# Two layers in one kernel: a new order for the last attention turn, the transposes of y, the stage border and the up maxima

**Profile.** How to read it: one execution, slowest core, us unless ns; L and a number is a source line. 1 busy time by engine, 2 the same in 40 slices (tenths; PEclk the granted TensorE clock), 3 DMA queues, 4 the chain that set the end, 5 groups by cost and what they waited for, 6 DMA issues and landing times. The chain is left out here.

```text
span 2691.4 us, 46057 instructions
## 1 busy us (share of the span) xinstructions
PE 2539.8 (94%) x16219; PEld 2367.6 (88%) x16219; DVE 1798.6 (67%) x2963; ACT 1353.1 (50%) x2358; POOL 461.1 (17%) x741
## 2 busy tenths in 40 slices
PE   5899999989999999999999999999999887998689
PEld 4688889989999999999999999999999765997567
DVE  8777775347767767666677677776666665239864
ACT  5421112345555555555555555555555545347764
POOL 3110100001111111111111111111111165016000
PEclk8899999999999999999999999999999898999889
DMA  7512233452222232222232222232222142112553
GB/s 198 189 63 92 81 102 109 136 160 78 75 76 75 82 102 77 80 81 68 83 112 70 82 73 75 77 108 81 80 69 82 36 135 77 30 34 93 227 153 113
DMA packets 199927, 256.51 MB, mean 95 GB/s; under 512 B 12140, under 2 KB 165740, under 8 KB 199781
## 3 DMA queue, kind: packets, MB, share of 16 engines
q1 hardware_dynamic: 191588, 247.25, 30.8%
q10 hardware_dynamic: 8192, 7.35, 0.8%
HBM read 204.74 MB, written 49.81 MB: 95 GB/s over the span
## 5 line engine op out<-in xcount | busy, mean ns | idle before, releaser
L1400 ACT ACTIVATE p_p<-psum,p_negm 112x751 f32<-112x751 f32 x256 | 224.8, 884 | 314.5 <-DVE p_negm L1505 314.5
L1482 DVE TENSOR_TENSOR p_kt<-psum,p_kt 64x376 fp32r<-64x376 f32 (+1 forms) x256 | 140.1, 547 | 208.1 <-ACT p_kt L1379 206.2
L1296 POOL TENSOR_TENSOR p_hold<-p_rinv 112x1 f32<-112x1 f32 x256 | 49.5, 193 | 1338.8 <-DVE p_rinv L1512 1338.8
L1517 DVE TENSOR_TENSOR p_pt<-psum,p_pt 125x448 fp32r<-125x448 f32 (+1 forms) x384 | 226.9, 618 | 15.4 <-ACT p_pt L1408 11.8
L1297 POOL TENSOR_SCALAR p_p<-p_p,p_rinv 112x751 f32<-112x751 f32 x256 | 234.2, 915 | 0.0
L1505 DVE TENSOR_REDUCE p_negm<-psum 112x1 f32<-112x751 f32 x256 | 227.4, 928 | 9.6 <-issue 4.9
L133 PE MATMUL psum<-kv_wh,p_ch 128*125 128x256 f32 x768 | 223.8, 291 | 0.9 <-DVE p_kt L1482 0.9
L133 PE MATMUL psum<-kv_wh,kv_ch 128*125 128x256 f32 x768 | 219.2, 285 | 3.1 <-DVE p_kt L1482 3.1
L135 PE MATMUL psum<-kv_wh,kv_cl 128*125 128x256 f32 x768 | 215.9, 281 | 0.0
L134 PE MATMUL psum<-kv_wl,p_ch 128*125 128x256 f32 x768 | 215.9, 281 | 0.0
L135 PE MATMUL psum<-kv_wh,p_cl 128*125 128x256 f32 x768 | 215.9, 281 | 0.0
(11 more groups left out here) (296 smaller groups left out, 7493.7 us busy)
## 6 DMA issues: line engine op xcount, KB each, us to landing
kv_land<-in_ctx_t SPq DMA_DIRECT2D x256, 376.0 KB, 3.3
p_q<-scratch_qT SPq DMA_DIRECT2D x64, 224.0 KB, 3.7
p_sq<-in_w_q SPq DMA_DIRECT2D x24, 384.0 KB, 3.6
scratch_wdq<-p_st SPq DMA_DIRECT2D x24, 384.0 KB, 2.6
scratch_upT<-all_y_all SPq DMA_DIRECT2D x10, 896.0 KB, 5.0
kv_wland<-in_wkv SPq DMA_DIRECT2D x8, 1024.0 KB, 8.9
p_ctxn<-in_ctx SPq DMA_DIRECT2D x8, 896.0 KB, 8.6
kv_x<-scratch_x SPq DMA_DIRECT2D x14, 512.0 KB, 3.7
```

Of the source, the lines that this page charges most:

```text
L1400: nc.scalar.activation(p[:, n % 4, 0:MK], psum[0:TT, 2 * i:2 * i + 2, :].rearrange("p a n -> p (a n)")[:, 0:MK], ACT.Exp, bias=negm[:, n % ...
L1482: ins = v.tensor_tensor(kt_[DH:P, 1 - par, 2 * j + e, t0:t1], bank[DH * e:DH * (e + 1), 0:t1 - t0], f(kt_[0:DH, 1 - par, 2 * j + e, t0:t1] ...
L1517: v.tensor_tensor(half_of_p(rows, h, c, 1), turned(rows, c), f(half_of_p(rows, h, c, 0)), ALU.subtract).then_inc(at_done, 1)
```

**Starting point.**

| what | value |
|---|---|
| median of three runs | 2687.4 us |
| profiled execution, its own time | 2693.22 us |
| its span in the trace | 2691.4 us, mean granted TensorE clock 0.974 |
| TensorE busy | 2539.8 us (94%) |
| VectorE busy | 1798.6 us (67%) |
| ScalarE busy | 1353.1 us (50%) |
| GpSimd busy | 461.1 us (17%) |

**Reference program.**

```python
# attention of layer 1
sim  = einsum('bhid,bhjd->bhij', q, k)             # 224 x 751 for each of 8 x 16 heads
out  = einsum('bhij,bhjd->bhid', softmax(sim), v)  # heads are put side by side
out  = layernorm(out @ Wout) * ln_scale + ln_bias
x    = x + tanh(g_xattn[1]) * out
# feed-forward of layer 1
y    = act_qdq(layernorm(x))                       # act_qdq: s = max|y| / 32767, round(y / s) * s
up   = act_qdq(y @ w_up.T)                         # weights were rounded to 4 bits in blocks of 32
gate = act_qdq(y @ w_gate.T)
sig  = round(sigmoid(gate) * 65536) / 65536        # clipped
gate = act_qdq(gate * sig)
o    = act_qdq(gate * up)
x    = x + tanh(g_ffn[1]) * (o @ w_down.T)
```

**Patch.** The scores of head 0 of the last turn (step N, reciprocals M) move into the turn before, and the last turn is put into a new order that has all three T of a head ahead of the W and B steps, one B more and the last P after the last A. In the output loop TensorE turns a tile of y one iteration later, ScalarE and VectorE split rows RA = 3 tiles ahead instead of 2, and for the last tile VectorE scales z instead of GpSimd and the maximum stands after the moments. At the border y is scaled ahead of the first weight's split, chunk 0 in four slices of 448 columns on which TensorE waits singly; VectorE takes the scaling of chunk 1 and the high halves of chunks 1 and 3. In the up tiles the maximum of the tile before stands ahead of the gates.

```diff
-               "S3 R3 G6 T21 T22 W1 G7 W2 A2 T30 G8 T31 T32 W3 G9 A3").split()
-LAST = ("S0 R0 W4 W5 T00 T01 S1 R1 W6 W7 T02 B0 A0 P0 T10 S2 R2 T11 T12 B1 P1 A1 T20 S3 R3 T21 T22 P2 A2 T30 T31 T32 P3 "
-        "A3").split()
+               "S3 R3 G6 T21 T22 W1 G7 W2 A2 T30 N0 G8 T31 T32 M0 W3 G9 A3").split()
+LAST = ("S1 R1 T00 T01 T02 W4 A0 W5 B0 S2 R2 T10 T11 P0 T12 W6 W7 A1 S3 R3 T20 T21 P1 T22 B1 A2 T30 T31 P2 T32 B2 A3 "
+        "P3").split()
...
 # gpsimd, output loop
                     if e >= 2:
                         pool.wait_ge(mv2_ready, e - 1)
+                        if e >= NE:
+                            pool.wait_ge(y_ready, e - 3)
                         moments(mv2, rs2, e - 2, 1e-5, rs2_ready)
-                    if e < NE:
+                    if e < NE - 1:
                         pool.wait_ge(z_ready, e + 1)
                         nc.gpsimd.tensor_tensor(z[:, e % 2, :], z[:, e % 2, :], scale_b[:, :], ALU.mult).then_inc(z_scaled, 1)
...
 # scalar, output loop: z, then
-                    if e >= 3:
-                        k = e - 3
-                        act.wait_ge(tr_ready, k + 1)
-                        nc.scalar.activation(y_all[:, :, P * k:P * (k + 1)],
+                    if 4 <= e < NE:
+                        transposed(e - 4)
...
+                    if e >= NE:
+                        transposed(e - 4)
...
 # vector, output loop
-                        if e + 2 < NE:
-                            split_rows(e + 2)
-                    if e >= 3:
-                        k = e - 3
-                        dve.wait_ge(y_ready, k + 1)
-                        v.tensor_reduce(ymax[0:P, k:k + 1], y[:, k % 2, :], AX.X, ALU.max, apply_absolute_value=True
-                                        ).then_inc(max_done, 1)
+                        if e + RA < NE:
+                            split_rows(e + RA)
+                    if 3 <= e < NE - 1:
+                        top(e - 3)
...
-                        dve.wait_ge(z_scaled, k + 1)
+                        if k < NE - 1:
+                            dve.wait_ge(z_scaled, k + 1)
+                        else:
+                            dve.wait_ge(z_ready, NE)
+                            v.tensor_tensor(z[:, k % 2, :], z[:, k % 2, :], scale_b[:, :], ALU.mult).then_inc(z_last, 1)
+                            dve.wait_ge(z_last, 1)
...
+                    if e >= NE - 1:
+                        top(e - 3)
...
 # tensor, output loop: the product of tile e, then
-                    if e >= 3:
-                        k = e - 3
+                    if e >= 4:
+                        k = e - 4
                         pe.wait_ge(y_ready, k + 1)
...
 # scalar, stage border
-                hi(0, 0, 0)
                 act.wait_ge(y_steps, 4)
-                for c in range(NC):
-
-                    chunk = slice(CH * c, CH * (c + 1))
-                    a(y_all[:, :, chunk], y_all[:, :, chunk], ACT.Copy, bias=MAGIC, scale=iy[:, :]).then_inc(y_scaled, 1)
-                    act.wait_ge(y_scaled, c + 1)
-                    a(yh[:, :, chunk], y_all[:, :, chunk], ACT.Copy, bias=-MAGIC).then_inc(y_hi, 1)
+                for kt in range(KD):
+                    if kt == 2:
+                        hi(0, 0, 0)
+                    y_scale(y_part(0, kt))
+                    y_high(y_part(0, kt), kt + 1)
+                y_scale(y_part(2))
+                y_high(y_part(2), KD + 1)
+                y_scale(y_part(3))
...
 # vector, stage border
-                lo(0, 0)
-                for c in range(NC):
-                    chunk = slice(CH * c, CH * (c + 1))
-                    dve.wait_ge(y_hi, c + 1)
...
+                dve.wait_ge(y_steps, 4)
+                v.tensor_scalar(y_all[y_part(1)], y_all[y_part(1)], iy[:, :], MAGIC, ALU.mult, ALU.add).then_inc(y_scaled_v, 1)
+                for kt in range(KD):
+                    if kt == 2:
+                        lo(0, 0)
+                        dve.wait_ge(y_scaled_v, 1)
+                        y_high(y_part(1), 1)
+                    dve.wait_ge(y_hi, kt + 1)
+                    y_low(y_part(0, kt))
+                y_low(y_part(1))
+                dve.wait_ge(y_hi, KD + 1)
+                y_low(y_part(2))
+                dve.wait_ge(y_scaled, KD + 2)
+                y_high(y_part(3), 2)
+                y_low(y_part(3))
...
 # vector, up tiles
-                    for i, j in enumerate(GATES[n]):
+                    if n:
+                        up_max(n - 1)
+                    for j in GATES[n]:
                         silu(j)
-                        if i == 0 and n:
-                            up_max(n - 1)
-                    if not GATES[n]:
-                        up_max(n - 1)
...
 # tensor, gate tiles
-                    pe.wait_ge(y_lo, c + 1)
+                    pe.wait_ge(y_lo, 1 if first else KD + c)
                     pe.wait_ge(o_read, e * NC + c + 1)
                     for kt in range(KD):
+                        if first and kt:
+                            pe.wait_ge(y_lo, kt + 1)
```

More of the change, by code:

```diff
@@ L1133, in phase_attention @@
         tr_ready, tr_read = s("tr_ready"), s("tr_read")
+        z_last = s("z_last")
         xt, z, y, aland, ah, al = o_xt, o_z, o_y, o_land, o_ah, o_al
@@ L1395, in unit @@
                             project(u, par, int(step[1]))
-                        elif step[0] == "S":
+                        elif step[0] in "SN":
                             for i in range(2):
-                                n = 2 * int(step[1]) + i
+                                n = 2 * int(step[1]) + i + (8 if step[0] == "N" else 0)
                                 act.wait_ge(mx_done, u * 8 + n + 1)
@@ L1422, in _, with transposed @@
                 run(act, unit)
-                for e in range(NE + 3):
-                    if e + 2 < NE:
-                        split_rows(e + 2)
+                def transposed(k):
+                    act.wait_ge(tr_ready, k + 1)
+                    nc.scalar.activation(y_all[:, :, P * k:P * (k + 1)],
+                                         psum[:, 4 + k % 2, 0:KD * P].rearrange("p (k t) -> p k t", k=KD),
+                                         ACT.Copy).then_inc(tr_read, 1)
+                for e in range(NE + 4):
+                    if e + RA < NE:
+                        split_rows(e + RA)
                     if e < NE:
@@ L1431, in _ @@
                                              bias=rs1[:, e % 2, 1:2], scale=rs1[:, e % 2, 0:1]).then_inc(z_ready, 1)
-                    if e >= 3:
-                        k = e - 3
-                        act.wait_ge(tr_ready, k + 1)
-                        nc.scalar.activation(y_all[:, :, P * k:P * (k + 1)],
-                                             psum[:, 4 + k % 2, 0:KD * P].rearrange("p (k t) -> p k t", k=KD),
-                                             ACT.Copy).then_inc(tr_read, 1)
+                    if 4 <= e < NE:
+                        transposed(e - 4)
                     if 2 <= e <= NE + 1:
@@ L1507, in unit @@
                                                 AX.X, ALU.max, negate=True).then_inc(mx_done, 1)
-                        elif step[0] == "R":
+                        elif step[0] in "RM":
                             for i in range(2):
-                                n = 2 * int(step[1]) + i
+                                n = 2 * int(step[1]) + i + (8 if step[0] == "M" else 0)
                                 dve.wait_ge(exp_done, u * 8 + (n + 1 + 2))
@@ L1565, in _, with top @@
                     v.tensor_scalar(tile[:, :], tile[:, :], tg[0:P, 1:2], None, ALU.mult).then_inc(ln_ready, 1)
+                def top(k):
+                    dve.wait_ge(y_ready, k + 1)
+                    v.tensor_reduce(ymax[0:P, k:k + 1], y[:, k % 2, :], AX.X, ALU.max, apply_absolute_value=True
+                                    ).then_inc(max_done, 1)
                 for e in range(NE + 3):
@@ L1589, in _ @@
                         own.wait()
+                        if k == NE - 1:
+                            dve.wait_ge(rs2_ready, k - 1)
                         v.bn_aggr(mv2[:, k % 2, :], st2[:, k % 2, :]).then_inc(mv2_ready, 1)
+                    if e >= NE - 1:
+                        top(e - 3)
             @block.tensor
@@ L1633, in unit @@
                             out_project(e, KI // 2 * half, KI // 2 * (half + 1))
-                        elif step[0] == "S":
+                        elif step[0] in "SN":
                             h = int(step[1])
+                            ahead = 1 if step[0] == "N" else 0
+                            side = 1 - par if ahead else par
                             if h == 0:
-                                pe.wait_ge(q_lo, u + 1)
-                                pe.wait_ge(pj_lo, u * NJ + (7 + 2))
+                                pe.wait_ge(q_lo, u + ahead + 1)
+                                pe.wait_ge(pj_lo, (u + ahead) * NJ + (7 + 2))
```

(48 more changed lines are left out.)

**Forecast.** The prediction took TensorE to bound most of the program, with the change acting where it waits. It summed 8 (last turn) + 2 (loop end) + 4.5 (border) + 5 (up products) = 19.5 us, so 2668 us, range 2657 to 2679 us.

**Outcome.** The kernel now needs 0.56% less time.

| what | before | after |
|---|---|---|
| median | 2687.85 us (4 runs, 2682.5 to 2689.78) | 2672.04 us (4 runs, 2671.6 to 2674.68) |
| ratio | | 0.9944, 95% interval 0.9931 to 0.9956 |
| profiled execution, its own time | 2693.22 us | 2671.6 us |
| its span | 2691.4 us | 2669.8 us, mean granted clock 0.977 |
| TensorE busy | 2539.8 us | 2531.7 us |

The kernel became 15.8 us faster by the medians. The two spans differ by 21.6 us, but 5.7 us of that lie ahead of all that was changed: the output of head 2 in the turn before the last is written at 2118.81 us of the span before and at 2113.09 us after. From there to the end it is 572.6 us before (2691.4 - 2118.81) and 556.7 us after, a difference of 15.9 us, which agrees with the medians.

What follows compares the result with a forecast made beforehand.

Steps and rivals of the forecast that it cites:

- The last turn: Last turn of the attention: moving head 0's scores into the turn before and closing each head earlier gains 8 us.
- head 0's softmax: Last turn: TensorE's 5.7 us wait goes, because the key projection of the turn before hides the softmax.
- the waits for turned halves of p: Last turn: of TensorE's 6.3 us, about as much was expected to return as shorter waits.
- a clock that falls less: Last turn: two or three us come back because fewer long gaps let the clock fall.
- the new order closes each head before the next softmax occupies ScalarE and VectorE: Last turn: the way the new order was to work, part of the 8 us counted there.
- The 5.3 us for the split of tile 2: TensorE's 5.3 us wait for the low half of an attention output tile vanishes, but is not counted as gain.
- Transposes a tile later: Output loop: should gain nothing, since the loop runs at GpSimd's pace, without a wait between tiles.
- The loop's end: End of output loop: last scaling moves to VectorE and the last moments stop waiting for it, about 2 us.
- The border: Stage border: with y ahead of the weight and the first chunk in quarters, the first product comes 4.5 us earlier.
- The up tiles: Up products: the maximum, 2 us, fills VectorE's wait for GpSimd's rounding; of TensorE's 8.8 us waits, 5 us counted.

**Why the prediction was right in its total and wrong in its parts.**

The time of 2672.0 us lies 4 us above the forecast of 2668 us and inside its range. The cause of the gain is a sum, not one thing. Counted in the two traces from head 2's output in the turn before the last to the end, 572.6 us became 556.7 us. Of these 15.9 us, 4.9 us come from the last two turns together with the start of the output loop, 4.5 us from the stage border, 2.2 us (1.6 + 0.6) from the loop and its end, 2.1 us from the up tiles, and 2.2 us from gate tiles that nobody meant to change. The total came out near the forecast partly by luck: two terms fell about 3 us short each (the last turn and the up tiles), and the gate tiles gave 2.2 us back. Without the gate tiles the gain is 13.7 us, against 19.5 us forecast.

**The last turn, forecast 8 us, measured 4.9 us.** The 8 us were 5.7 us for head 0's softmax, nothing for the waits for turned halves of p, which were to return as shorter ones, and two or three us from a clock that falls less. The direction was right: with the order of the two turns put back alone the turns took 6.4 us longer, and the 5.7 us wait was back. The step that failed was that the new order closes each head before the next softmax occupies ScalarE and VectorE. It does not: head 1's scores stand ahead of head 0's transposes in the list, and each engine keeps that order. The waits for halves of p therefore grew from 6.6 to 9.5 us, and TensorE's waits in the turn went only from 13.2 to 10.4 us. With head 0's transposes moved ahead of head 1's scores they went to 7.4 us, and the last turn took 35.6 us instead of 38.5 us (the total did not fall, as the gate tiles and the part behind the up tiles took 3.5 us more in that kernel).

What the traces leave for the 6.2 us of the turns is 2.8 us of waits, some 2.7 us for the last half product (12 matmuls 0.23 us apart), which moved behind the last head, and a rest of 0.7 us. The half product costs nothing in its new place: with the split two tiles ahead the start of the loop took 11.07 us with it, and before the change 11.03 us without it. For the rest of 0.7 us the clock is a candidate that no run isolates: the mean granted clock over the turns was 0.87 before and 0.89 after. So of the two or three us from the clock at most 0.7 us came. The scores of head 0 cost the turn before 1.35 us (8.09 to 9.44 us from head 2's to head 3's output), which the 6.2 us already contain.

**The 5.3 us for the split of tile 2, not counted: right.** The wait was to vanish on TensorE without shortening the time, because the loop runs at another engine's pace. TensorE's wait fell to 0.4 us and the loop kept its 6.2 us a tile. With the split two tiles ahead again TensorE waited 2.6 us, and z of tile 1 still came 1.3 us earlier after the last turn. What the prediction missed is the price of splitting three ahead: ScalarE stood 5.7 us in front of a tile still being loaded, with z of tile 0 behind it. That is the 1.3 us by which the loop starts later. Splitting three ahead gives most of it back in the loop (next paragraph), so that with two ahead again the total was no shorter.

**Transposes a tile later gain nothing: right for the pace, wrong for the change.** The reason given was that the loop runs at GpSimd's pace, and the 6.2 us a tile stayed. What the prediction missed in it is that VectorE's split slows GpSimd: in tiles with a split two of GpSimd's small instructions take 1.04 and 0.55 us instead of 0.51 and 0.26 us, and without one a tile takes 5.2 to 5.4 us, 0.8 us less. That is where the 0.6 us of the loop come from: with the split three ahead three tiles at the end have no split beside them, with two ahead only two, and with two ahead again the loop took 72.4 us, against 71.5 us in the changed kernel. With the old order of the turns, the later transposes and the split three ahead the loop took 71.4 us against 72.1 us before, so nothing is left for the transposes on their own. With the new order and the transposes put back it took 74.7 us: TensorE, now earlier, stood 7.35 us in front of a y that did not exist, once, with the next product behind it, GpSimd idled 2.0 us, and tile 4 came 2.3 us late.

From head 2's output in the turn before the last to z of tile 13 it is 137.3 us before, 138.4 us with the old order and later transposes, 134.8 us with the new order and early transposes, and 131.8 us with both (all but the first with the other parts of the change). The new order is worth 6.6 us beside the later transposes, and these 3.1 us beside the new order. That the two are worth more together than one by one rests on the kernel before as the fourth corner, which splits two tiles ahead; the same sum changes little by that (132.2 us with two ahead, 131.8 us with three, both with the new order and later transposes). The prediction added them as if they were apart.

**The loop's end, forecast 2 us, measured 1.6 us, for another reason.** The prediction put it down to GpSimd's last scaling moving to VectorE. With that kept and only the transposes put back, the end took 11.1 us, as it did before (11.0 us), so that move alone gave nothing. What shortened it is the later transposes and the order that came with them on ScalarE, where the last y no longer stands behind copies of transposed tiles. Whether they would have done so without the move to VectorE no run shows.

**The border, forecast 4.5 us, measured 4.5 us.** y was to go ahead of the weight, with the first chunk in quarters. From the maxima's reduction to the first product it went from 9.8 to 5.3 us, and with the old border put back alone it took 9.7 us. TensorE's wait there fell from 9.1 to 4.6 us, and the chain of waits holds no transfer any more. Which of the parts brings how much was not measured.

**The up tiles, forecast 5 us, measured 2.1 us.** The maximum was to fill the time in which VectorE waits for GpSimd, so that the splits of weights behind it come earlier. The term was mis-sized. TensorE's waits for split weights went from 8.8 to 6.0 us, with 1.0 us for a scale added. VectorE's idle time ahead of gates fell from 14.2 to 10.3 us, but the nine splits, more of which now run beside GpSimd, became slower, from 7.5 to 11.6 us in all, so that the two together stayed: 21.6 us before, 21.9 us after. With the maximum put back alone the splits took 9.5 us. What VectorE gained lies in the products of the gates, 29.6 us instead of 31.6 us. VectorE's and GpSimd's timeline after show one:

```profile
2410.06 1.89 DVE L2054 TENSOR_TENSOR p_wl<-p_land,p_wh 128x512 fp32r<-128x512 f32 x1
```

```profile
2409.73 1.68 POOL L1926 TENSOR_SCALAR p_sig<-p_sig 128x1792 f32<-128x1792 f32 x1
```

A split that takes 0.68 us with GpSimd idle took 1.89 us here: it started 0.33 us behind a GpSimd instruction and ended 0.54 us behind that one's end (2411.95 and 2411.41 us). Three more splits did the same. The Trainium skill, SBUF — State Buffer, section "SBUF: two separate sides", states that a VectorE instruction with two SBUF inputs and a GpSimd instruction that reads SBUF contend for a shared port pair, an exclusive lock that the first to start holds for its whole instruction while the other is blocked. By that rule, the trace agrees in the main: the split ended 0.54 us behind GpSimd's instruction, a little less than its own 0.68 us.

With the maximum put back alone the up tiles took 1.7 us longer than in the changed kernel. The 2.1 us also hold a loss that no part of the change is shown to cause: some 50 of the 128 us of the up tiles ran at the wider spacing of matmuls that the last section shows (0.2067 instead of 0.2028 us), and none did before. From these numbers that is an estimated 0.9 us, without which the term would be 3.0 us.

**The gate tiles, not forecast, 2.2 us.** The same 576 matmuls lie 0.2067 us apart before and 0.2028 us after. Putting the old border back did not bring the wider spacing back; putting the transposes of y back, or head 0's transposes ahead of head 1's scores, did. So it is part of the measured gain, but no part of the change is shown to cause it.

**What to carry to other kernels.**

In a list of steps that all engines follow, read the order for each engine: a softmax that TensorE has already left behind still stands in front of the next copies on ScalarE and VectorE. When a change lets one engine reach a loop earlier, look for what it will then wait on in its own order; a later transpose that is worth nothing alone can be what keeps the gain. An idle gap on VectorE beside a busy GpSimd is not free room: the maxima that moved took 2.0 us in either place, but splits that moved with them ran up to 2.8 times slower (1.89 us for 0.68 us). And when an engine sets the pace of a loop, look at what runs beside it: here GpSimd's tile took 6.2 us with a split of VectorE beside it and 5.2 to 5.4 us without.

**What the runs showed of the hardware that was not expected.**

Matmuls of 448 columns with a weight load each ran at two steady spacings at a granted clock of 1.00, 0.2067 and 0.2028 us. The gate tiles took 125.12 us in three kernels (before, transposes a tile earlier, T of head 0 ahead) and 122.96 to 122.98 us in the other five: 576 times 0.0039 us is 2.2 us. Both occur within one execution: after the change the up tiles ran at the wider spacing from 2385 to 2399 us and from 2418 to 2452 us and at the closer one from 2402 to 2412 us and from 2455 us on, while before the change they ran at the closer one, behind gates at the wider. These are TensorE's timeline rows in the gate tiles, first before, then after.

```profile
2300.10 0.37 PE L133 MATMUL psum<-p_yh,p_wh 128*128 128x448 f32 x1
2300.31 0.37 PE L134 MATMUL psum<-p_yl,p_wh 128*128 128x448 f32 x1
2300.51 0.37 PE L135 MATMUL psum<-p_yh,p_wl 128*128 128x448 f32 x1
2300.72 0.37 PE L133 MATMUL psum<-p_yh,p_wh 128*128 128x448 f32 x1
```

```profile
2300.21 0.36 PE L133 MATMUL psum<-p_yh,p_wh 128*128 128x448 f32 x1
2300.41 0.36 PE L134 MATMUL psum<-p_yl,p_wh 128*128 128x448 f32 x1
2300.61 0.37 PE L135 MATMUL psum<-p_yh,p_wl 128*128 128x448 f32 x1
2300.82 0.36 PE L133 MATMUL psum<-p_yh,p_wh 128*128 128x448 f32 x1
```

What sets the one or the other stays open. It is worth 2.2 us here, more than one part of this change, and it can hide or feign such a part in a total.

The other surprise is in the output loop: a split of VectorE, and the sum that follows it, lengthened two small GpSimd instructions that stood beside them, from 0.51 to 1.04 us and from 0.26 to 0.55 us, 0.8 us a tile. Over the eight intervals from tile 2 to tile 10 of the changed kernel that is an estimated 6.5 us, more than any part of this change gave.
